# Another order of VectorE's and ScalarE's statements in the loop of the first phase

## The edit

ScalarE's and VectorE's statements in one iteration stand in another order; no statement is added, dropped or altered, and TensorE's, GpSimd's and the DMA queue's lists stay as they are. `pivots(g, k, k)` is the same as `reciprocals(g, k)` and `update(g, k)`. On ScalarE:

```diff
             for i in range(NC + 1):
                 c1, c2, c3 = iteration(i)
                 f = solve_of(i)
+                if f is not None:
+                    keep_values(f - 1)
                 if c3 is not None:
                     copy_forward(c3, 0)
                     copy_forward(c3, 1)
+                    copy_forward(c3, 2)
                 if c2 is not None:
                     lora_tanh(c2)
-                if c3 is not None:
-                    copy_forward(c3, 2)
                 nc.scalar.preload_act_table_set(LOGS)
+                if c1 is not None:
+                    square(c1)
                 if c3 is not None:
                     key_scales(c3)
-                if c1 is not None:
-                    square(c1)
-                if f is not None:
-                    keep_values(f - 1)
+                if f is not None:
                     left_sides(f)
-                    inverse_out(f)
                 if c1 is not None:
                     inverse_std(c1)
-                nc.scalar.preload_act_table_set(TANHS)
-                if c2 is not None:
-                    decay_tanh(c2)
+                if f is not None:
+                    inverse_out(f)
                 if c3 is not None:
                     key_parities(c3)
+                nc.scalar.preload_act_table_set(TANHS)
+                if c2 is not None:
+                    decay_tanh(c2)
                 if f is not None:
                     first_products(f, 0)
                 if c2 is not None:
                     copy_k(c2)
                     decay_exp(c2)
+                    copy_r(c2)
                 if f is not None:
                     first_products(f, 1)
                     second_solutions(f)
                     cross_products(f, 0)
-                if c2 is not None:
-                    copy_r(c2)
+                    cross_products(f, 1)
+                if c2 is not None:
                     decay_factors(c2, 0)
+                    gate_tanh(c2)
                     decay_factors(c2, 1)
-                if f is not None:
-                    cross_products(f, 1)
-                if c2 is not None:
-                    gate_tanh(c2)
+                    decayed_parities(c2, 0)
+                    decay_factors(c2, 2)
                 if f is not None:
                     cross_products(f, 2)
-                if c2 is not None:
-                    decayed_parities(c2, 0)
                 if c3 is not None:
                     copy_v(c3)
                 if f is not None:
                     copy_y(f, 0)
+                if c2 is not None:
+                    decay_factors(c2, 3)
+                if f is not None:
                     copy_y(f, 1)
-                if c2 is not None:
-                    decay_factors(c2, 2)
-                    decay_factors(c2, 3)
                 if c3 is not None:
                     similarities(c3, 0)
                     similarities(c3, 1)
```

On VectorE:

```diff
                 c1, c2, c3 = iteration(i)
                 f, g = solve_of(i), factor_of(i)
                 n1, _, n3 = iteration(i + 1) if i + 1 < NC + 2 else (None, None, None)
+                if c2 is not None:
+                    product(c2, 0)
                 if g is not None:
                     factor_start(g)
-                    pivots(g, 18, 18)
+                if c2 is not None:
+                    product(c2, 1)
+                if g is not None:
+                    reciprocals(g, 18)
+                    update(g, 18)
+                if i == NC:
+                    clear_weights()
+                if g is not None:
                     reciprocals(g, 17)
-                if c2 is not None:
-                    product(c2, 0)
-                if g is not None:
                     update(g, 17)
                     reciprocals(g, 16)
-                if c2 is not None:
-                    product(c2, 1)
+                    update(g, 16)
+                if c3 is not None:
+                    key_normalised(c3)
+                if g is not None:
+                    reciprocals(g, 15)
+                    update(g, 15)
+                    reciprocals(g, 14)
+                if c2 is not None:
                     mixed(c2, 0)
                 if g is not None:
-                    update(g, 16)
-                    reciprocals(g, 15)
-                if c3 is not None:
-                    key_normalised(c3)
-                if i == NC:
-                    clear_weights()
+                    update(g, 14)
                 if c2 is not None:
                     mixed(c2, 1)
                 if g is not None:
-                    update(g, 15)
-                    pivots(g, 14, 14)
                     reciprocals(g, 13)
+                    update(g, 13)
+                    reciprocals(g, 12)
+                    update(g, 12)
+                    reciprocals(g, 11)
+                    update(g, 11)
+                    reciprocals(g, 10)
                 if c2 is not None:
                     product(c2, 2)
                 if g is not None:
-                    update(g, 13)
-                    reciprocals(g, 12)
+                    update(g, 10)
+                    reciprocals(g, 9)
+                    update(g, 9)
                 if c2 is not None:
                     mixed(c2, 2)
-                if g is not None:
-                    update(g, 12)
-                    pivots(g, 11, 10)
-                    reciprocals(g, 9)
-                if c2 is not None:
                     scan(c2)
-                if g is not None:
-                    update(g, 9)
-                    reciprocals(g, 8)
+                if f is not None:
+                    first_solution(f, 0)
+                    second_sums(f, 0)
                 if c2 is not None:
                     decay_sums(c2)
-                if f is not None:
-                    second_sums(f, 0)
-                    first_solution(f, 0)
-                if c2 is not None:
                     clip(c2, 0)
-                    clip(c2, 1)
-                if g is not None:
-                    update(g, 8)
-                    reciprocals(g, 7)
-                if c2 is not None:
-                    product(c2, 3)
-                if f is not None:
-                    second_sums(f, 1)
-                    first_solution(f, 1)
                 if i == NC:
                     scale_weights()
+                if g is not None:
+                    reciprocals(g, 8)
+                    update(g, 8)
+                if c2 is not None:
+                    product(c2, 3)
+                if i == NC:
+                    mix_coefficients(0)
+                    mix_coefficients(1)
+                if g is not None:
+                    reciprocals(g, 7)
                 if c2 is not None:
                     mixed(c2, 3)
+                if f is not None:
+                    first_solution(f, 1)
+                    second_sums(f, 1)
                 if g is not None:
                     update(g, 7)
+                if i == NC:
+                    mix_coefficients(2)
+                if c2 is not None:
+                    decayed(c2, 0)
+                if g is not None:
                     reciprocals(g, 6)
-                if c2 is not None:
-                    decayed(c2, 0)
-                    decayed(c2, 1)
+                    update(g, 6)
+                if c2 is not None:
+                    clip(c2, 1)
                 if f is not None:
                     second_sums(f, 2)
                     first_solution(f, 2)
                 if i == NC:
-                    for n in range(4):
-                        mix_coefficients(n)
+                    mix_coefficients(3)
                 if g is not None:
-                    update(g, 6)
                     reciprocals(g, 5)
                 if c2 is not None:
                     gated(c2)
-                    product(c2, 4)
+                    decayed(c2, 1)
                 if g is not None:
                     update(g, 5)
+                if f is not None:
+                    odd_heads(f, 0)
+                if c2 is not None:
+                    product(c2, 4)
+                if i == NC:
+                    mix_coefficients(4)
+                if c2 is not None:
+                    mixed(c2, 4)
+                if g is not None:
                     reciprocals(g, 4)
-                if f is not None:
-                    odd_heads(f, 0)
-                if c2 is not None:
-                    mixed(c2, 4)
+                    update(g, 4)
                 if f is not None:
                     odd_heads(f, 1)
+                if c2 is not None:
+                    decayed(c2, 2)
                 if g is not None:
-                    update(g, 4)
                     reciprocals(g, 3)
+                    update(g, 3)
+                    reciprocals(g, 2)
+                    update(g, 2)
+                    reciprocals(g, 1)
```

(139 more changed lines are left out.)

## The computation

```python
xw = x + dxprev * (time_maa_w + mw)            # five mixes: w, k, v, r, g
r, k, v = xr @ Wr, xk @ Wk, xv @ Wv
g = jax.nn.silu(xg @ Wg)
w = time_decay + jnp.tanh(xw @ decay_w1) @ decay_w2
w_h = -jnp.exp(heads(w)); cs = jnp.cumsum(w_h, axis=2); cs_b = cs - w_h
cs_f_s = jnp.clip(cs - cs[:, :, T//2:T//2+1, :], -60.0, 60.0)
cs_b_s = jnp.clip(cs_b - cs_b[:, :, T//2:T//2+1, :], -60.0, 60.0)
A = (jnp.tril(einsum('bhtk,bhsk->bhts', r_h * exp(cs_f_s), k_h * exp(-cs_f_s)))
     + jnp.triu(einsum('bhtk,bhsk->bhts', r_h * exp(-cs_b_s), k_h * exp(cs_b_s)), 1))
kn = k_h / jnp.maximum(norm(k_h), 1e-12)
P = jnp.eye(T) + jnp.exp(jnp.clip(temp * einsum('bhtk,bhsk->bhts', kn, kn), -20.0, 20.0))
y = einsum('bhts,bhsk->bhtk', A, jnp.linalg.solve(P, v_h))
```

## The kernel as it stood

| what | value |
|---|---|
| time, median of 3 (lowest to highest) | 829.73 us (827.14 to 834.33) |
| the profiled execution: time, span | 830.57 us, 828.8 us |
| its mean granted TensorE clock | 0.858 |
| TensorE matmuls / VectorE / ScalarE busy | 85% / 70% / 47% of the span |
| chain that ended last, by engine | PE 54%, DVE 27%, issue 8%, ACT 5%, DMA 3% |
| pivots: L1811, L1819, L1804, busy | 131.1, 108.2, 50.9 us |
| eviction of the inverse, ScalarE L1246 | 28 times, 1043 ns each |

### Profiler output for the unedited kernel

One profiled execution on the slowest core, in us unless ns is written; L12 is line 12 of the kernel. 1 busy time (PEld: TensorE's weight loads), 2 busy tenths in 40 slices (PEclk: granted clock), 3 DMA queues, 4 the chain that ended last, 5 costly groups with the idle time before them and its releaser, 6 DMA issues.

```text
span 828.8 us, 28548 instructions
## 1 busy us (share of the span) xinstructions
PE 700.9 (85%) x12434; PEld 544.3 (66%) x12434; DVE 581.1 (70%) x1752; ACT 387.8 (47%) x694; POOL 32.3 (4%) x43
## 2 busy tenths in 40 slices
PE   4988957998999898897898868699878889978967
PEld 3765634786786685685685656377656778857745
DVE  5565697898996997897897698553665488594220
ACT  1455625556646655565542643452415243452331
POOL 7000000000000000000000000000000000000000
PEclk9999976899898798898686659787889789897998
DMA  7122200200201102102210221301030003030010
GB/s 278 55 78 89 100 1 12 101 3 22 92 4 45 68 4 68 58 3 81 59 47 1 80 70 35 86 5 36 2 100 5 21 2 100 14 89 13 25 35 11
DMA packets 29476, 41.40 MB, mean 50 GB/s; under 512 B 16053, under 2 KB 25407, under 8 KB 29224
## 3 DMA queue, kind: packets, MB, share of 16 engines
q1 hardware_dynamic: 29352, 39.58, 15.0%
HBM read 25.02 MB, written 14.55 MB: 48 GB/s over the span
## 4 chain that ended last, share of the span: by engine, by line
PE 54%; DVE 27%; issue 8%; ACT 5%; DMA 3%; SPq 2%; DVEq 0%; ACTq 0%
PE bank L620 29%; PE bank L621 25%; DVE suo L1811 5%; DVE suo L1819 4%; DVE prod L1688 1%; DVE gm L1846 1%; DVE din_m L1863 1%; DVE at L1775 1%; DVE xs L1707 1%; ACT din_m L1231 1%; DVE pv L1878 1%; DMA yin<-y_spill 1%; SPq L542 1%; DVE rdiag L1804 1%; DMA gone_s<-in_gone 1%
## 5 line engine op out<-in xcount | busy, mean ns | idle before, releaser
L1811 DVE SCALAR_TENSOR_TENSOR suo<-suo,rdiag 128x342 f32<-128x342 f32 (+5 forms) x360 | 131.1, 406 | 0.5
L1819 DVE TENSOR_TENSOR suo<-suo 128x342 f32<-128x342 f32 (+5 forms) x360 | 108.2, 342 | 0.0
L621 PE MATMUL bank<-gm 32*32 32x19 f32 x3072 | 68.8, 223 | 23.9 <-issue 14.4
L621 PEld LDWEIGHTS bank<-gm 32*32 32x32 f32 x3072 | 66.5, 163 | 27.4 <-issue 18.6
L621 PEld LDWEIGHTS bank<-left,tx 64*64 64x64 f32 x1920 | 59.4, 138 | 8.0 <-issue 6.0
L621 PE MATMUL bank<-tx,left 64*64 64x53 f32 x1920 | 62.0, 221 | 3.0 <-ACT tat L1320 3.0
L621 PEld LDWEIGHTS bank<-tx,left 64*64 64x64 f32 x1920 | 59.3, 137 | 6.7 <-issue 6.3
L620 PE MATMUL bank<-hn,wfc_s 128*128 128x296 f32 x192 | 59.0, 465 | 5.0 <-DVE hn L1968 5.0
L621 PE MATMUL bank<-left,tx 64*64 64x38 f32 x1920 | 61.7, 228 | 0.2
L1246 ACT ACTIVATE tx<-bank,block_s 32x912 f32<-32x912 f32 (+1 forms) x28 | 28.6, 1043 | 67.5 <-PE bank L621 67.3
L620 PE MATMUL bank<-wpr_s,hact 128*128 128x192 f32 (+1 forms) x288 | 55.5, 346 | 3.3 <-ACT hact L1373 2.2
(11 more groups left out here) (188 smaller groups left out, 1217.6 us busy)
## 6 DMA issues: line engine op xcount, KB each, us to landing
at_spill<-at SPq DMA_DIRECT2D x8, 888.0 KB, 3.9
atc<-at_spill SPq DMA_DIRECT2D x8, 888.0 KB, 5.4
pat<-in_patches SPq DMA_DIRECT2D x8, 864.0 KB, 5.0
h_spill<-hbuf SPq DMA_DIRECT2D x8, 222.0 KB, 4.5
gate_spill<-th SPq DMA_DIRECT2D x8, 222.0 KB, 2.4
y_spill<-yT SPq DMA_DIRECT2D x8, 222.0 KB, 2.5
out<-osb SPq DMA_DIRECT2D x16, 96.0 KB
wproj_s<-in_wkvrg SPq DMA_DIRECT2D x1, 1152.0 KB, 8.0
```

The costliest lines, as they stand in the source:

```text
L621: return nc.tensor.matmul(o, l, r, start=start, stop=stop, tile_position=at_tile)
L1811: stt(out=o_m[:, l, 0:N2 * k].rearrange("p (c i) -> p c i", i=k), in0=s_m[:, l, N2 + k, 0:k].unsqueeze(1).broadcast_to([128, N2, k]), scal ...
L1819: tt(rest, rest, o_m[:, l, 0:N2 * k].rearrange("p (c i) -> p c i", i=k), ALU.subtract).then_inc(fstep, 1)
```

## On the chip

Run time went up by 0.78%.

The kernel after the change took 835.88 us (median of 20 runs, 828.57 to 847.29), the kernel before 831.79 us (20 runs, 821.96 to 840.22): a ratio of 1.0078, with a 95% interval of 1.0048 to 1.0107. It is slower by 0.8%, where 814 us was forecast. Some executions of a kernel are over 1.5% longer than its fastest; the ratios leave them out and the medians don't, so a ratio isn't quite the quotient of two medians. The profiled execution of the kernel after took 829.18 us (span 827.4 us, mean granted clock 0.856), about as long as that of before, so the difference of the medians isn't to be read from the two spans. It is read from the loop, where both traces show what the change took away and what it added.

The account below looks back on a forecast made before the run. No engine is full; handovers where one engine waits for another bound the kernel. 3 + 2.5 - 1.5 = 4 us for each of six iterations, 24 us at most, two thirds counted as 16 us: 814 us, between 800 and 830.

Parts of the forecast that it names:

- the debit for this eviction: ScalarE evicts the inverse only after the inverse deviation; TensorE's first products should start 1.5 us later in each iteration.
- the gains: Per iteration, 3 us from filled VectorE waits, and perhaps 2.5 us from earlier odd heads and fourth mix.
- the third that the forecast took off: Savings meet the next wait, so only two thirds of 24 us were counted: 16 us.
- the start of the inverse: TensorE starts the inverse after VectorE's waits; pivots 2 to 0 and the factor's end fill these: 3 us less.
- the chain of waits: From the first backward copy at 335.51 us, waits said to take 6.5 us until TensorE's inverse at 342.02.
- VectorE's waits at the turn: At the iteration's turn, 1.41 us for similarities and 3.60 for backward heads get filled; odd heads avoid the fifth-mix wait, 2.15.
- The feared first mix: VectorE forms the first mix behind three more pivots; claimed to come only just in time, with no separate size.
- The way to the other side: Later first mix and inverse hold TensorE 3 to 4 us per iteration, freed waits reappear at backward heads: about 836 us.

## Afterwards

### Why the prediction was wrong

**The main cause.** The change makes the kernel slower because ScalarE evicts the inverse only after the inverse deviation, whose variance TensorE multiplies behind the inverse; TensorE's first products, which read the evicted inverse, then wait. With this one statement put back in the changed kernel the time fell from 835.88 to 817.82 us; with it moved alone in the kernel before, the time rose from 831.26 to 846.87 us. All the rest of the new order, without it, is 1.3% faster than before (0.6 to 2.0%).

**The step that failed** is the debit for this eviction, put at 1.5 us in each of six iterations, 9 us in all: "the eviction is 2 times 1.04 us". It measured 18 us, the difference between the medians with and without this one statement. The statement holds TensorE in only four iterations, since the first with a factor has no solve yet and the last no inverse deviation. In the two later ones of the four the eviction is two instructions, and TensorE's new wait measured 0.79 and 1.29 us, about as forecast. In the first two solving iterations it is four instructions of the same 1.04 us, 4.18 us in all, and the wait was 2.96 and 3.32 us; with the slow matmuls behind it an iteration became 7.1 and 7.4 us longer (64.85 against 57.75 us from the first inverse to the second, 64.86 against 57.42 to the third). The count on the page before could have told it: 28 such instructions for ten solves aren't two each. This is one of two terms that were mis-sized; the other is the gains, below.

**What was missed altogether** is what follows a long wait. The stretch in which TensorE stood idle for 2.96 us has a mean granted clock of 0.78; behind it the clock was at its lower level, 0.50 of full speed (1.2 of 2.4 GHz), through the first products and the projection behind them, and then at 1.00 again. The windows of the kernel after (length; busy time of PE, PEld, DVE, ACT and POOL; granted clock; DMA share and GB/s):

```profile
171.80:174.80 3.00, 0.04 (x4) 0.02 (x2) 3.00 (x12) 2.95 (x4) 0.00 (x0) 0.78 0.00 0
174.80:180.10 5.30, 5.30 (x97) 5.22 (x97) 5.30 (x22) 2.75 (x4) 0.00 (x0) 0.50 0.00 0
180.10:183.60 3.50, 3.50 (x17) 2.48 (x15) 1.54 (x5) 0.88 (x1) 0.00 (x0) 0.50 0.02 5
184.70:187.70 3.00, 3.00 (x104) 2.99 (x104) 1.11 (x1) 0.78 (x2) 0.00 (x0) 1.00 0.00 0
```

and of the kernel before at the same matmuls:

```profile
169.90:172.90 3.00, 3.00 (x99) 2.92 (x97) 3.00 (x9) 2.94 (x6) 0.90 (x1) 1.00 0.00 0
172.90:174.80 1.90, 1.90 (x17) 1.42 (x15) 1.90 (x8) 1.23 (x2) 0.00 (x0) 1.00 0.04 9
```

The Trainium skill, in "TensorE: Matmul & The Clock Gate" (Part 1: The HAM clock gate), says that the slow clock is the default and activity releases it, and that the clock events of the kernels measured there have only these two levels. The trace agrees: 0.50 behind the wait, and 1.00 once TensorE had worked again from 174.8 to 184.7 us.

The first products took 5.35 us for 2.99 and the projection 3.5 us for 1.9, so the wait of 3 us cost 4 us more, twice. The waits of the four iterations add up to 8.4 us (2.96, 3.32, 0.79 and 1.29), the slow matmuls to 8 us (twice 2.36 and 1.6): 16 us, beside 18 us between the medians with and without this one statement. From the first inverse to the fifth the trace shows the same, 253.07 us against 237.10.

**The gains fell well short of the forecast, and weren't all where they were seen.** Six iterations were credited with 5.5 us each ahead of the debit, 33 us, or 22 after the third that the forecast took off. With the eviction put back the kernel was 13 us faster than before (831.26 to 817.82 us); from inverse to inverse its four iterations were 0.3 us longer and 3.1, 2.9 and 5.5 us shorter, 2.8 us on average. So the debit as measured wouldn't by itself have turned the forecast: 33 less 18 us still is a gain, and it took gains of 13 us to make it a loss. The forecast put 3 us of each 5.5 on the start of the inverse, since the chain of waits passed through VectorE for 6.5 us, from the first backward copy at 335.51 us to the inverse at 342.02 us. TensorE was not waiting there; its own timeline, before the change:

```profile
335.06 1.01 PE L620 MATMUL bank<-kn,blocks_s 128*128 128x444 f32 x2
336.01 0.74 PE L621 MATMUL bank<-re,ke 32*64 32x74 f32 x32
336.68 1.27 PE L620 MATMUL bank<-hbuf,means_s 128*128 128x296 f32 x6
337.88 0.73 PE L621 MATMUL bank<-hbuf,means_s 128*64 128x148 f32 x8
338.54 0.74 PE L621 MATMUL bank<-re,ke 32*64 32x74 f32 x32
339.21 0.77 PE L620 MATMUL bank<-m,w2a_s 128*128 128x296 f32 x2
339.91 0.48 PE L621 MATMUL bank<-m,w2a_s 128*64 128x148 f32 x4
340.32 0.77 PE L620 MATMUL bank<-m,w2a_s 128*128 128x296 f32 x2
341.01 0.48 PE L621 MATMUL bank<-m,w2a_s 128*64 128x148 f32 x4
342.02 1.19 PE L621 MATMUL bank<-gm 32*32 32x19 f32 x60 [0.53 <-DVE at L1775]
```

It did heads, means and mixes for all but 0.53 us, and no more than this wait could be won at that point. In all six iterations such waits add up to 6.0 us before the change, where 18 us were forecast: 0.25 to 0.81 us in five, and 3.36 us in the last, all of them gone after it. The other gains stand elsewhere: in the third solving iteration TensorE's two waits within the similarities, 1.74 us for the odd heads and 1.63 us for ScalarE, became one of 1.49 us, and the gate's projection no longer waits 0.58 us for the fourth mix. That VectorE's waits at the turn would be filled was right: 2.15, 1.41 and 3.60 us became 0.15 us and none. But filled waits of VectorE aren't time won: part came back as a wait of 2.88 us elsewhere, for 0.74 us before.

**The feared first mix**, which VectorE forms behind three more pivots than before, was rightly called just in time in most iterations (a wait of 0.26 us in the first solving one). It did hold TensorE in the first factoring iteration (8.38 us for 3.70) and in the last one (2.77 us for none). But with the first mix alone put back the kernel took 831.28 us, which the intervals don't tell from the 835.88 us of the changed kernel, and in the first factoring iteration the wait passed to the second mix. With the mix put back as well as the eviction it took 817.22 us, and with the eviction alone 817.82 us.

**The way to the other side that the prediction named** gave about 836 us, which is what was measured, but by luck in the number: it had TensorE held for 3 to 4 us in each iteration by the later mix and inverse, and measured were about 7 us in two iterations and 1 us in two others.

**What stays open.** In the two profiled executions the changed kernel reached the last similarities of the loop 5.06 us later (466.53 against 461.47 us) and yet ended 1.4 us earlier. Of this, 3.4 us are the change's: the wait of 3.36 us before the last of the six inverses is gone, which starts at 482.28 instead of 480.63 us. The rest was made up behind it, in code that wasn't changed: at the inverse after that (555.75 against 556.58 us) the changed kernel is already ahead. Why that code ran faster in this execution isn't shown. Over 20 runs each the changed kernel is 4 us slower.

### What to carry to other kernels

On an engine that runs its list in order, a statement on which others wait should not be put behind one that waits for a later result of the same producer: here ScalarE waited 5.65 us for a matmul that follows the inverse, and for the last 3.5 us of them the inverse lay ready. Before a stretch of the chain of waits is booked as a gain, look at the other engine's own timeline in that stretch, since a chain through VectorE doesn't say that TensorE was idle: of 6.5 us TensorE was idle for 0.53. And price a statement per iteration, from its instruction count there, since the first and last iterations of a pipeline can run another form of it.

### What the hardware showed that was not expected

A wait of TensorE of 3 us cost 7 us in two iterations of the changed kernel: the matmuls after it ran at a granted clock of 0.50, and 96 of them took 5.35 instead of 2.99 us, while after waits of 0.79 and 1.29 us they took 2.99 us. The price of a wait is not proportional to its length. Nor is it fixed: with the eviction moved alone, 96 such matmuls took 4.49 us after a wait of 3.81 us and 5.34 us after one of 3.73. And with only the first mix put back they took 5.34 us in the last iteration with no wait just before them, so a long wait is not the only thing that goes before a low clock.

On ScalarE an instruction over 32 partitions takes as long as one over 128: four of 32x912 took 4.18 us and two of 128x912 took 1.97 us, about 1 us each. Evicting half of the blocks in twice as many instructions doubles the time.
